# A small transformer stack on eight cores: the residual turned back into the attended tokens' bank, delay coefficients on the values' spectrum, one load for each weight, and a new order

## The edit

1. In `wo` the stack's residual is no longer added by DVE. PE turns the layer's input (`yT`, now one column wider, so that both halves can be read without the shift) back into the bank of the attended tokens, and the products with `wo` accumulate on it, with a split of the output in two halves. ACT (DVE for one of the four) copies the sum to SBUF. The shifted upper half is written beside the lower half of the same bank, so one instruction takes the moments and one normalises.
2. Layer 0's `down` for `y0` goes. POOL adds the first residual from layer 1's attended tokens.
3. The delay coefficients multiply the values' spectrum instead of the inverse transform, without the division, which moves into the sum with `x`; `x` with the output bias is summed earlier by POOL.
4. In cross attention the second attention and the difference have banks of their own, and the value bias comes through POOL.
5. Each weight of each layer has its own tile, transfer and semaphore, and the loads are steps of ORDER.
6. ORDER and the division of steps between engines are new. Among the weight-only steps, `qs`, `vg` and `vs` come before layer 0's projections, `ks` moves from layer 0 to layer 1, and of the twenty `warm` steps three instead of eight stand ahead of `agg.0` and five stand behind `ffn.1`.

```diff
-WEIGHTS = {"corr_w": 4 * 128, "corr_bv": 1, "lngb": 2 * LAYERS, "b1": LAYERS * 6, "cb": 7,
-           "wqk0": 2 * INNER, "wv": LAYERS * INNER, "wo": LAYERS * 4 * 128, "w1": LAYERS * 2 * HID,
-           "q1": DHID, "q2": DHID, "wqk1": 2 * INNER, "w2": LAYERS * 3 * 128, "cw": 10 * 128}
-
-ROWS = {"bq": 128, "bk": 128, "dft_sums": 256, "bo": 128, "scales": 2 * LAYERS * DH,
-        "bv": 2 * 128, "bg": 128, "taps": 3 * DHID, "conv_b": DHID}
+WEIGHTS = {"corr_w": 4 * 128, "corr_bv": 1, "lngb": 2 * LAYERS, "b1": LAYERS * 6, "cb": 7, "q1": DHID, "q2": DHID, "cw": 10 * 128,
+           "wqk0": 2 * INNER, "wv0": INNER, "wo0": 4 * 128, "w1_0": 2 * HID, "w2_0": 3 * 128,
+           "wqk1": 2 * INNER, "wv1": INNER, "wo1": 4 * 128, "w1_1": 2 * HID, "w2_1": 3 * 128}
+
+ROWS = {"bq": 128, "bk": 128, "dft_sums": 256, "scales": 2 * LAYERS * DH,
+        "bo": 128, "bv_c": 128, "bv": 2 * 128, "bg": 128, "taps": 3 * DHID, "conv_b": DHID}
...
-    warm.0 warm.1 warm.2 warm.3 gelu.1 sst warm.4 warm.5 stx sct sb sxn spk spq wvo sco vhat wt small coef warm.6 warm.7
-    agg.0 norm.0 agg.1 warm.8 tables norm.1 warm.9 mask.0.0 ldr ss.0.0.1 yT.0.0 pk.0.0 pq.0.0 mask.0.1 yT.0.1 warm.10
-    rot.0.0.1 pk.0.1 pq.0.1 rot.0.0.0 add.0.0.1 tq.0.0 ss.0.1.1 kn.0.0 rot.0.1.1 tk.0.0 pv.0.1 scores.0.0 ss.0.0.0
-    kn.0.1 rot.0.1.0 add.0.1.1 warm.11 tq.0.1 sm.0.0.0 ss.0.1.0 warm.12 warm.13 sm.0.0.1 tk.0.1 nm.0.0.0 magnitudes
-    pv.0.0 nm.0.0.1 qs scores.0.1 ks pT.0.0.0 sm.0.1.0 sm.0.1.1 pT.0.0.1 oT.0.0.0 nm.0.1.0 oT.0.0.1 nm.0.1.1 wo.0.0
-    pT.0.1.0 hs.0.0 hm.0.0 pT.0.1.1 xn.0.0 oT.0.1.0 qw oT.0.1.1 hT.0.0 parts wo.0.1 gu.0.0.1 gu.0.0.0 hm.0.1 gu.0.0.2
-    hs.0.1 vr xn.0.1 yT.1.0 rounding kw hb.0.0 hT.0.1 ss.1.0.1 pk.1.0 add.1.0.1 kn.1.0 gu.0.1.2 gu.0.1.0 gu.0.1.1
-    rot.1.0.1 ss.1.0.0 pq.1.0 yT.1.1 exp.1 mask.1.0 rot.1.0.0 pq.1.1 pk.1.1 rot.1.1.0 ss.1.1.1 kn.1.1 tq.1.0 tk.1.0
-    tq.1.1 scores.1.0 pv.1.1 rot.1.1.1 add.1.1.1 sm.1.0.1 sm.1.0.0 taps vg tap.1.0 tk.1.1 nm.1.0.1 mask.1.1 pv.1.0
-    scores.1.1 pT.1.0.1 ss.1.1.0 nm.1.0.0 pT.1.0.0 sm.1.1.1 sm.1.1.0 tap.1.2 oT.1.0.1 nm.1.1.1 vs oT.1.0.0 nm.1.1.0
-    down.0.0 tap.2.1 pT.1.1.1 wo.1.0 tap.2.0 pT.1.1.0 hm.1.0 oT.1.1.1 hs.1.0 tap.0.3 xn.1.0 oT.1.1.0 down.0.1 wo.1.1
-    hT.1.0 hm.1.1 hb.1.1 hs.1.1 tap.1.1 xn.1.1 gu.1.0.0 gu.1.0.1 gu.1.0.2 hT.1.1 down.1.0 z_moments.0 gu.1.1.0 gu.1.1.1
-    tap.0.0 gu.1.1.2 zn.0 tap.0.2 exp.0 warm.14 down.1.1 zT.0 z_moments.1 s2.0 s1.0 zn.1 p2.0 vc.0 warm.15 p1.0 tap.1.3
-    tap.2.2 zT.1 a.0 p1T.0 s1.1 s2.1 p1.1 p2.1 mix.0 hb.1.0 tap.2.3 gelu.0 p1T.1 vc.1 a.1 warm.16 quant.0 c127.0 tap.0.1
-    mix.1 dT.0 hb.0.1 c127.1 quant.1 warm.17 h.0.1 h.0.0 dT.1 hq.0.1 h.1.0 am.0.0 h.1.1 silu hqT.0.1 am.0.1 hqT.0.0
-    warm.18 hq.0.0 am.1.0 am.1.1 hq.1.0 hq.1.1 warm.19 hqT.1.0 hqT.1.1 ffn.0 ffn.1
+    lbias warm.0 sst warm.1 exp.0 lcw lw1.1 lconv lrows sct sb sxn stx spk spq wvo small sco vhat wt xb coef warm.2 qs
+    agg.0 norm.0 vg agg.1 lwqk.0 yT.0.0 vr norm.1 tables ss.0.0.1 lwv.0 vs pk.0.0 warm.3 add.0.0.1 lw2.1 yT.0.1 pq.0.0
+    pk.0.1 pq.0.1 rot.0.0.1 rot.0.0.0 kn.0.0 pv.0.0 ss.0.0.0 rot.0.1.0 ss.0.1.1 tq.0.0 kn.0.1 mask.0.0 rot.0.1.1
+    add.0.1.1 tk.0.0 tq.0.1 scores.0.0 sm.0.0.0 ss.0.1.0 mask.0.1 sm.0.0.1 pv.0.1 tk.0.1 warm.4 nm.0.0.0 scores.0.1
+    magnitudes pT.0.0.0 nm.0.0.1 sm.0.1.0 sm.0.1.1 warm.5 pT.0.0.1 nm.0.1.0 oT.0.0.0 oT.0.0.1 nm.0.1.1 hm.0.0 wo.0.0
+    pT.0.1.0 hs.0.0 pT.0.1.1 gelu.0 mask.1.0 oT.0.1.0 oT.0.1.1 xn.0.0 hT.0.0 wo.0.1 parts hm.0.1 gu.0.0.1 hs.0.1
+    gu.0.0.0 xn.0.1 gu.0.0.2 rounding taps warm.6 tap.2.3 ldr hT.0.1 yT.1.0 tap.0.0 gu.0.1.0 tap.0.3 gu.0.1.1 pk.1.0
+    lw2.0 tap.0.1 ss.1.0.1 gu.0.1.2 pq.1.0 yT.1.1 qw add.1.0.1 ks pq.1.1 pk.1.1 kn.1.0 rot.1.0.1 rot.1.0.0 ss.1.0.0
+    tq.1.0 rot.1.1.0 warm.7 tk.1.0 tq.1.1 ss.1.1.1 rot.1.1.1 scores.1.0 add.1.1.1 ltaps kn.1.1 tap.2.1 sm.1.0.1
+    tap.0.2 ss.1.1.0 sm.1.0.0 pv.1.0 warm.8 tk.1.1 nm.1.0.1 nm.1.0.0 mask.1.1 scores.1.1 pT.1.0.1 sm.1.1.0 sm.1.1.1
+    pT.1.0.0 nm.1.1.0 pv.1.1 oT.1.0.0 oT.1.0.1 wo.1.0 lwv.1 nm.1.1.1 pT.1.1.0 hb.1.1 tap.2.2 pT.1.1.1 tap.1.1 hm.1.0
+    hs.1.0 exp.2 oT.1.1.0 oT.1.1.1 xn.1.0 gelu.1 wo.1.1 tap.1.2 hT.1.0 hs.1.1 hm.1.1 gu.1.0.0 xn.1.1 gu.1.0.1 gu.1.0.2
+    kw hT.1.1 down.1.0 z_moments.0 gu.1.1.0 tap.1.0 gu.1.1.1 gu.1.1.2 exp.1 warm.9 zn.0 down.1.1 zT.0 z_moments.1
+    hb.0.1 s1.0 tap.1.3 zn.1 s2.0 warm.10 p1.0 zT.1 tap.2.0 p2.0 lw1.0 vc.0 p1T.0 s2.1 lwo.1 a.0 s1.1 p2.1 p1.1 mix.0
+    warm.11 lq p1T.1 vc.1 c127.0 a.1 warm.12 quant.0 mix.1 dT.0 quant.1 c127.1 hb.0.0 warm.13 am.0.0 am.0.1 h.0.1
+    h.0.0 am.1.0 lwqk.1 hq.0.0 dT.1 hq.0.1 hb.1.0 h.1.0 h.1.1 lwo.0 am.1.1 hqT.0.0 hq.1.0 warm.14 hq.1.1 hqT.0.1
+    hqT.1.0 hqT.1.1 ffn.0 ffn.1 warm.15 warm.16 warm.17 warm.18 warm.19 silu
...
-EITHER = ("nm", "pT", "pv", "tk", "tq", "oT", "add", "sm", "hqT", "hq", "kn", "tap")
+EITHER = ("wo", "nm", "pT", "pv", "tk", "tq", "oT", "add", "sm", "hqT", "hq", "kn", "tap")
 ON_VECTOR = {tuple([word.split(".")[0], *map(int, word.split(".")[1:])]) for word in """
-    add.0.1.1 add.1.1.1 hq.0.0 hq.1.0 hq.1.1 hqT.1.1 kn.0.0 nm.1.0.0 nm.1.1.0 nm.1.1.1 oT.0.0.0 oT.0.0.1 oT.1.0.0
-    oT.1.0.1 pT.0.0.1 sm.0.1.0 tap.0.1 tap.0.2 tap.1.1 tap.1.2 tap.1.3 tap.2.1 tap.2.2 tk.0.1 tk.1.1
+    add.0.1.1 add.1.1.1 hq.0.0 hq.0.1 hq.1.0 hqT.0.1 hqT.1.1 nm.0.1.1 nm.1.0.1 nm.1.1.1 oT.0.0.0 oT.0.0.1 oT.1.0.0
+    oT.1.0.1 oT.1.1.1 pT.0.0.1 pT.0.1.1 pT.1.0.0 tap.0.1 tap.1.1 tk.0.1 tk.1.1 wo.1.1
...
-        return [("cs", *args), ("g", *args)]
+        return [("g", *args), ("s2c", *args), ("cs", *args)]
...
-    if step[0] == "hs":
+    if step[0] == "wo":
...
+        def halves(u):
+
+            return u[:, 0:6 * DHALF].rearrange("p (a n) -> p a n", a=2)[:, :, 0:DHALF]
...
-            sp.wait_ge(rows_cleared, 2)
-            sp.dma_start(bo_row[0:1, :], row("bo")).then_inc(bo_loaded, 16)
-            load("wqk0", "wqk0", first_loaded)
-            load("wv", "wo", values_loaded)
-            sp.dma_start(q1[:, :], packed("q1")).then_inc(q_loaded, 16)
-            sp.dma_start(q2[:, :], packed("q2")).then_inc(q_loaded, 16)
-            sp.wait_ge(pool_set, 1)
-            for n in range(3):
-                sp.dma_start(conv_rows[32 * n:32 * n + 1, :], row("conv_b")).then_inc(conv_loaded, 16)
-            sp.dma_start(cross_rows[:, :, :].rearrange("p a n -> p (a n)"), row("bv", "bg")).then_inc(cross_rows_loaded, 16)
-            sp.dma_start(tap_w[:, :, :].rearrange("p k o -> p (k o)"), row("taps")[0].partition_broadcast(128)).then_inc(
-                taps_loaded, 16)
-            load("w1", "w1", w1_loaded)
-            load("wqk1", "cw", rest_loaded)
-
-            work = {"ldr": value_rows_in, "ffn": store}
...
+            work = {"ldr": value_rows_in, "ffn": store, "lbias": biases_in, "lq": quantised_in, "lconv": conv_in,
+                    "lrows": cross_rows_in, "lcw": cross_in, "ltaps": taps_in, "lwqk": projections_in, "lwv": values_in,
+                    "lwo": outputs_in, "lw1": ff_first_in, "lw2": ff_second_in}
...
+            def biased_tokens():
+                pool.wait_ge(x_loaded, 16)
+                pool.wait_ge(biases_loaded, 16)
+                for b in range(NB):
+                    last = pool.tensor_tensor(x0_biased[:, b, :], x0[:, b, :], biases[:, 0, :], ALU.add)
+                last.then_inc(x0_biased_ready, 1)
...
-                if l == 0:
-                    pool.wait_ge(*banks.taken("down", 0, b))
-                    pool.tensor_tensor(xs[:, b, :], x1[:, b, :], y0[:, b, :], ALU.add).then_inc(xs_ready.sem, 1)
+                if l == LAYERS - 1:
+                    pool.wait_ge(*y1_ready(l, b))
+                    pool.tensor_tensor(xs[:, b, :], x1[:, b, :], unshifted(l, b), ALU.add).then_inc(xs_ready.sem, 1)
+
+            def with_value_bias(l, b):
+                pool.wait_ge(biases_loaded, 16)
+                pool.wait_ge(*banks.taken("down", l, b))
+                pool.tensor_tensor(biased_base[:, b, :], x2[:, b, :], biases[:, 1, :], ALU.add).then_inc(base_ready.sem, 1)
...
-            def turned_transforms():
+            def delayed_spectra():
                 dve.wait_ge(*banks.full("coef"))
-                dve.wait_ge(c_loaded, 16)
+                dve.wait_ge(*banks.taken("vhat"))
                 u = banks.of("coef")
-                dve.reciprocal(coef_inv[:, :], u[:, 2 * NB:3 * NB]).then_inc(dsteps.sem, 1)
-                dve.wait_ge(*dsteps.next())
                 for b in range(NB):
                     for n in range(2):
-                        last = dve.tensor_scalar(turned_dft[:, b, n, :], const("inverse_dft"), u[:, n * NB + b:n * NB + b + 1],
-                                                 coef_inv[:, b:b + 1], ALU.mult, ALU.mult)
-                    last.then_inc(turned_ready.sem, 1)
-                dve.wait_ge(*turned_ready.after(NB - 1))
-                dve.sem_inc(*banks.frees("coef"))
```

(126 more changed lines are left out.)

134 lines of the change are left out of this document (75 added, 59 removed).

## The program it belongs to

```python
x = x + autocorrelation(layernorm(x), ctx)      # 9 best delays of the values, softmax weights, @ Wo + bo
x = x + local_stack(layernorm(x))               # two layers, below
x = x + cross_attention(layernorm(x), ctx)      # gate * char2sub + (1 - gate) * sub2char
x = x + ternary_conv_ffn(layernorm(x))          # int8 tokens, ternary w1, 3 taps, silu, ternary w2

def _layer(x):                                  # of local_stack
    h = shift_token(x)                          # the upper 64 features come from the token before
    q, k, v = split(h @ wqkv)                   # 8 heads of 64
    q, k = rotary_xpos(l2norm(q) * qs, l2norm(k) * ksc)
    o = local_attention(q, k, v)                # window 64, one block back
    x = x + o @ wo
    h = shift_token(x)
    h = layernorm(h) * lg + lb
    a, g = split(h @ w1 + b1)                   # 341 each
    return x + (a * gelu(g)) @ w2 + b2
```

## Where the time went without the edit

| | before |
|---|---|
| device time, median of 3 runs | 107.0 us (106.02 to 107.09) |
| profiled execution: its own time | not listed beside its span |
| span of the profiled execution, slowest core | 103.9 us (cores from 103.3 to 103.9) |
| granted TensorE clock, mean of a core | 0.993 to 1.000 |
| busy PE, DVE, ACT, POOL | 92.7, 77.2, 60.9, 37.8 us |
| chain of waits, share of the span | PE 55%, DVE 18%, ACT 17%, issue 5%, POOL 2% |
| DMA | 6.78 MB, nearly all of it in the first 26 us |

### Profiler output for the unedited kernel

One profiled execution on the slowest core, in us unless ns is written; L12 is line 12 of the kernel. 1 busy time (PEld: TensorE's weight loads), 2 busy tenths in 40 slices (PEclk: granted clock), 3 DMA queues, 4 the chain that ended last, 5 costly groups with the idle time before them and its releaser, 6 DMA issues.

```text
span 103.9 us, 2023 instructions; the slowest of 8 cores (103.3 to 103.9 us)
## 1 busy us (share of the span) xinstructions
PE 92.7 (89%) x616; PEld 63.9 (61%) x616; DVE 77.2 (74%) x268; ACT 60.9 (59%) x173; POOL 37.8 (36%) x64
## 2 busy tenths in 40 slices
PE   6998989689899968979989999999979999997970
PEld 2376567225464847766646755687768779775840
DVE  3225657869999885799898999987576776896471
ACT  0520620264519997784778569998195778536540
POOL 5600001329788817202089957503522200320000
PEclk9999999999999999999999999999999999999997
DMA  2999999998100000000000000000000000000001
GB/s 57 192 274 253 230 280 268 275 314 322 52 0 0 0 3 6 0 0 0 0 0 0 6 6 0 1 0 0 0 6 0 0 0 3 0 6 0 3 0 50
DMA packets 2828, 6.78 MB, mean 65 GB/s; under 512 B 353, under 2 KB 1661, under 8 KB 2561
## 3 DMA queue, kind: packets, MB, share of 16 engines
q1 hardware_dynamic: 2076, 5.78, 19.7%
q10 hardware_dynamic: 741, 0.87, 3.4%
HBM read 6.52 MB, written 0.13 MB: 64 GB/s over the span
## 4 chain that ended last, share of the span: by engine, by line
PE 55%; DVE 18%; ACT 17%; issue 5%; POOL 2%; DVEq 0%
ACT prob L1226 7%; PE bank L1520 4%; PE bank L1376 4%; PE bank L1377 3%; PE bank L1560 3%; PE bank L1578 3%; PE bank L1782 3%; PE bank L1621 3%; PE bank L1630 2%; ACT L1341 2%; PE bank L1588 2%; PE bank L1571 2%; PE bank L1537 2%; PE bank L1598 2%; DVE t_sin L921 2%
## 5 line engine op out<-in xcount | busy, mean ns | idle before, releaser
L680 POOL TENSOR_TENSOR rstd<-meanvar,minus_half 128x1 f32<-128x1 f32 x10 | 5.5, 554 | 35.0 <-DVE meanvar L747 27.0
L686 POOL TENSOR_TENSOR rnorm<-ssqc,minus_half 128x8 f32<-128x8 f32 x8 | 13.6, 1695 | 7.7 <-DVE ssqc L909 7.6
L1226 ACT ACTIVATE prob<-bank,nmax,rnorm 128x128 f32<-128x128 f32 x32 | 14.2, 472 | 0.0
L1376 PE MATMUL bank<-zeros 128*128 128x512 bf16 x20 | 9.1, 454 | 1.0 <-DVE zeros L1155 1.0
L1520 PE MATMUL bank<-wqk_weights,yT 128*128 128x512 f32 x16 | 8.0, 611 | 1.4 <-ACT yT L1196 1.4
L1377 PE MATMUL bank<-zeros 128*128 128x512 bf16 x20 | 9.1, 455 | 0.0
L1201 ACT ACTIVATE sq<-bank 128x512 f32<-128x512 f32 x8 | 4.8, 599 | 4.1 <-PE bank L1520 4.1
L708 POOL TENSOR_TENSOR prob<-prob,rinv 128x256 f32<-128x256 f32 x10 | 6.0, 612 | 3.2 <-DVE rinv L958 3.1
L1341 ACT ACT_TABLE_LOAD x4 | 5.1, 1283 | 3.4 <-issue 3.3
L1226 ACT ACTIVATION_READ_ACCUMULATOR prob<-bank,nmax,rnorm 128x1 f32 x32 | 7.0, 219 | 0.0
L907 DVE TENSOR_REDUCE ssq<-sq 128x8 f32<-128x512 f32 x8 | 5.4, 678 | 1.1 <-ACT sq L1201 1.1
(11 more groups left out here) (285 smaller groups left out, 241.6 us busy)
## 6 DMA issues: line engine op xcount, KB each, us to landing
wqk_weights<-weights_in SPq DMA_DIRECT2D x1, 1536.0 KB, 19.9
wv_weights<-weights_in SPq DMA_DIRECT2D x1, 1024.0 KB, 11.7
tap_w<-rows_in SPq DMA_DIRECT2D x1, 768.0 KB, 13.6
w_weights<-weights_in SPq DMA_DIRECT2D x1, 682.0 KB, 15.8
wqk_weights<-weights_in SPq DMA_DIRECT2D x1, 512.0 KB, 8.8
q<-weights_in SPq DMA_DIRECT2D x2, 256.0 KB, 12.7
cst<-constants_in ACTq DMA_DIRECT2D x1, 320.0 KB, 6.4
cst<-constants_in ACTq DMA_DIRECT2D x1, 256.5 KB, 4.8
```

Source lines behind the costliest of these rows:

```text
L686: pool.tensor_tensor(rnorm[:, b, heads], ssqc[:, b, heads, 0], minus_half[:, :], ALU.pow).then_inc(rnorm_ready.sem, 1)
L1226: last = act.activation(prob[:, b, s, h, :], banks.of("sim", l, b, s)[:, h * 128:h * 128 + 128], ACT.Exp, bias=nmax[:, b, n:n + 1], scale= ...
L1376: pe.matmul(u[:, :], zeros[:, :], zeros[:, :].unsqueeze(1).to_broadcast([128, 4, 128]), start=True, stop=True).then_inc(*banks.fills("warm ...
```

## On the chip

Change in run time: -0.9%.

| | before | after |
|---|---|---|
| device time, median of 18 runs | 106.83 us (105.90 to 107.36) | 105.79 us (105.16 to 106.75) |
| ratio to the kernel before | | 0.991, 95% interval 0.988 to 0.994 |
| profiled execution: its time; span of the slowest core | not listed; 103.9 us | 106.48; 104.7 us |
| spans of the eight cores | 103.3 to 103.9 us | 101.0 to 104.7 us |
| busy PE, DVE, ACT, POOL | 92.7, 77.2, 60.9, 37.8 us | 90.6, 75.6, 58.8, 42.7 us |

The change made the kernel 1.0 us faster (0.9%). The prediction had 2.2 us. The device time is the slowest core's, and where the two part the text says so.

The account below looks back on a forecast made before the run. The prediction took TensorE to bound layer 1, where most of the change acts, with the chain alternating between engines elsewhere. Its terms, 1.7 + 0.45 + 0.4 + 0.2 - 0.5 = 2.2 us, gave 104.8 us, range 102.2 to 108.0.

Parts of the forecast that it names:

- fewer products of zeros and a held queue: Ahead of the search and in the loads: TensorE at 1.2 GHz some 3 us longer, late ternary weights; 108.5 us with both.
- The loads should all land before their steps: Weight loads: all expected in time, with the first output weights, last in the queue, the most exposed; no term in the sum.
- Layer 1 is bound by TensorE: Layer 1: PE busy 5.00 of 5.00 us in both windows was taken as the limit where most of the change acts.
- a term of 1.7 for the products that leave layer 1: Layer 1: 2.5 us net off PE, counted as 1.7 us because ACT and DVE take over part of the way.
- The delay part: Delay step: one short DVE step saved, 0.2 us.
- the copies of gate values and context rows: Ahead of the first projections: these copies give back about 0.5 us.
- the copy of `ks`: Layer 0's softmax stretch: this copy leaves it, 0.45 us won.
- The second normalising instruction: Both layers: one instruction of 0.23 us saved about once in each, 0.4 us.

## Afterwards

### Why the prediction was wrong: the gains came, and two losses that it had set aside took more than half of them

**The main cause of the measured outcome.** By the starts of certain DVE instructions in the traces (medians over the cores) the change wins 2.95 us along the layers and in cross attention, loses 0.4 us net in layer 0's softmax, where DVE waits for weights, and loses 1.3 us in the search, because only four instead of twelve products of zeros run ahead of it. These four run at 1.2 GHz themselves, PE then stands idle for 1.1 to 2.8 us until the context lands, and its first real products run at 1.2 GHz too: 1.19 and 1.91 us for two groups that took 0.61 and 1.03. With twelve such products put back into the kernel after it took 104.27 instead of 105.79 us (ratio to the kernel before 0.979), and the spectra came 1.5 us earlier. With all but four cut from the kernel before, that one took 108.74 us instead of 106.9, and none of the ten stretches behind the search's spectra made up for any of it. Net: 1.0 us faster, where 2.2 us were forecast.

The Trainium skill, "TensorE: Matmul & The Clock Gate", section "Wait — 56ns, not 53.3ns?", gives 426.7 ns from start to start for 512 columns on a cold array and 215.7 ns on a warm one. The traces agree: 0.43 us between the products of zeros at the start of the kernel after (1.39, 1.82, 2.24 us on core 3), and 0.22 us between those at 5.08 and 5.30 us when twelve are put back.

**The step that failed: leaving out the cold start.** The prediction named fewer products of zeros and a held queue as the strongest way to the slower side, but kept both out of the sum. The cold start was no mere possibility: the first group of products took 1.19 to 1.20 us on all eight cores, where it had taken 0.61 to 0.65. The new order has two such steps, of two products each, ahead of the search instead of six, the chain of the kernel before runs through the search from the first product on, and a late start there has nothing to hide behind. It could be priced: in the kernel before the groups for the context and the biases take 0.61 and 1.03 us, and twice that is, as an estimate, up to 1.6 us more. Measured were 1.3 us, and the term belonged in the sum with its sign.

**"The loads should all land before their steps": wrong for one.** SyncE's list places the value rows between the loads and waits 11.3 us there for DVE, from 9.4 to 20.8 us. The prediction took the first output weights, last in the queue, for the most exposed. It was the quantised (ternary) weights, third from the last, because DVE reads them in the middle of layer 0's softmax: it waited for them on five of eight cores, up to 1.41 us. The prediction named just these weights and this wait as a way to the slower side, but gave them no term in the sum. With the value rows placed behind all loads the kernel took 105.32 us, and that stretch 0.7 us less (median; on the slowest core it had taken 14.6 us, and with the loads freed it takes 11.7 on all); with the twelve products of zeros put back as well, 103.11 us (ratio 0.968).

**"Layer 1 is bound by TensorE": the size was right by luck, the reason wrong.** Between layer 1's first rotation and the cross attention's first normalised tokens the change won 1.66 us, against a term of 1.7 for the products that leave layer 1. But with most of these products left out of the kernel before (PE busy 2.9 us less), it took 106.58 us, ratio 0.996, and the two stretches up to the cross attention gave 0.3 us. PE busy for 5.00 of 5.00 us, from 60 to 65 and from 70 to 75 us, said that PE had work waiting. It didn't say that nothing else stood right behind it: ACT's eight exponentials of 3.5 us and DVE's maxima and divisions were as late. The window between those two, which the prediction passed over, shows it (kernel before, core 5; busy us and instructions of PE, PEld, DVE, ACT, POOL; PEclk, DMA share, GB/s):

```profile
65.00:70.00 5.00, 4.88 (x45) 3.78 (x43) 4.58 (x20) 4.92 (x20) 1.40 (x1) 1.00 0.01 0
```

ACT is as full as PE there, and DVE nearly. Cutting ACT's copies besides gave 0.994 and no shorter stretch. Swapping two of the divisions between DVE and POOL, as the kernel after has them, cost 3%, and with the norm's place changed too 0.6%. Of what was tried only the kernel after, with products, divisions, norms and copies all moved, has the gain; the new place of divisions and norm together with the lighter products was not tried. Which share each has stays open.

**The smaller terms.** The delay part won 0.33 us (0.2 forecast): one DVE step less ahead of the first product. The stretch with the copies of gate values and context rows ahead of layer 0 is 0.07 us longer, not 0.5: they fall into the time in which the second batch is normalised. The softmax of layer 0, with the loads freed, is 0.35 us shorter, against 0.45 us for the copy of `ks`. Two gains were not forecast: 0.44 us up to layer 0's first maximum, where the first batch's keys are now normalised by POOL, and 0.48 us in cross attention, where the second attention has a bank of its own. The causes named here for the smaller terms are read from the order and not tested. The second normalising instruction (0.4 us forecast for both layers) lies inside longer stretches and can't be told apart.

### What to carry to other kernels

If the chain runs through a kernel's first products, what PE does before them belongs to their price: read the idle time ahead of them and the duration of one product at each clock level, and put the difference into the sum. A wait written into a queue of loads holds all loads behind it, so look for the earliest reader behind it, not for the last load. A full engine is no proof of a bound: take its work out of the kernel before (a short product in place of a long one keeps the order) and see whether the stretch gets shorter before a gain is put on it. And where the metric is the slowest core, look at each core's own waits: the wait that took 0.7 us on the median core took 2.9 us on the slowest.
